# Clearing the value and stack buffers ahead of the first use of x, part of it on VectorE

## The chip, the cores and the metric

The kernel runs on all 8 cores of one Trainium2 chip. Each core computes one of the 8 sequences of the batch and no core talks to another. The metric is the device time in microseconds of the slowest core; less is better.

## What is computed

Each core has x of 512 positions by 128 channels in float32 and applies a retention layer and then an attention layer with a mixture of experts. Cut to what matters here:

```python
x = x + attn(layernorm(x))     # rotary, 16 heads of 8, causal with decay, group norm, Wo
x = x + ffn(layernorm(x))      # rms, causal softmax attention of 16 heads, then 4 gated experts

def layernorm(x, eps=1e-05):
    m, v = mean(x), var(x)     # over the 128 channels
    return (x - m) / sqrt(v + eps)
```

The first `layernorm` of x is where the change lies in time; everything else in the program comes after it.

## The kernel before, in words

The program is written engine by engine. A table of steps (`TABLE`) fixes one order, and each engine takes from it, in that order, the steps that it has work for (`take`). Engines wait for one another on semaphores alone. A step name has numbers behind it that say which tiles it works on; a tile is 128 positions by 128 channels.

The steps named below are these. `LN 0` and `LN 1` are the layer norm of tiles 0 and 1, and of tiles 2 and 3: VectorE (DVE) takes the statistics (`ln`, `moments`, L789 and L792) and adds the epsilon (`lead_v`, L798), GpSimd (POOL) raises the variance to the power -0.5 (`lead_root`, L1045, result `lead_y`), and DVE writes the normed rows `nat` (L801, one instruction for each tile). `XT 0` and `XT 1` are their transposes on TensorE (PE, L399), copied to `cT` by ScalarE (ACT, L647). `Q1 t` is the product of tile t with the weights of q, k and v (PE, L406), `RP t` the rotation of q and k (DVE, L812 to L815) with tables that arrive by DMA as `sb_rope`. `HI`, `LO` and `S1` split q and k into a high and a low part, store these in the buffers `stack_q` and `stack_k`, and transpose them for the scores `SC`. `WM n` are n products of zeros on PE whose result nobody reads (L624); `WM 37` stands first in PE's order and waits for `zeros`, which DVE clears (L1032).

Three sets of buffers are cleared on chip: `v1x` and `v2x`, in which values stand among zeros (in `v2x` with a column of ones for each head), and the unused columns of the two stacks (again with a column of ones in `stack_k`). POOL does this: `v1x` ahead of everything in the table, the stacks in step `CL 0`, and `v2x` in step `CL 1`. `stack_k`'s ones are waited for by PE at its first stacked transposes, `v2x`'s clear by ACT at its first copy of the second layer's values, and `v2x`'s ones by PE at its first weighing of them, once each. Loads of x, tables and weights are issued by SP and ACT at the start of the program.

Of the kernel before, what the change touches and what calls it, by code (L numbers as in the profile page):

```python
# [17 lines left out]
H, D = 16, 8  # L18
NT = T // 128
# [4 lines left out]
G = H // J  # L24
# [8 lines left out]
SW = 32  # L33
SHIFT = 3 * D
# [30 lines left out]


TABLE = """
WM 37, LN 0, CL 0, LN 1, XT 0, Q1 0, WM 1, Q1 1, XT 1, RP 0, HI 1 0 0, HI 1 1 0, V1 0, RP 1
LO 1 1 0, LO 1 0 0, HI 1 0 1, Q1 2, WM 1, QT 0, Q1 3, RP 2, HI 1 1 1, V1 1, LO 1 0 1, RP 3, S1 1 0, S1 0 0
CL 1, QT 1, ST 0, V1 2, LO 1 1 1, S1 0 1, HI 1 0 2, HI 1 1 2, ST 1, LO 1 0 2, V1 3, ST 2, LO 1 1 2, QT 2  # L70
SC 0 0, S1 1 1, SC 0 1, S1 0 3, S1 0 2, S1 1 2, SC 1 1, SC 1 0, RO 0, SC 2 0, SC 2 1, N1 0, S1 1 3, GV 0
GR 0, WM 1, GN 0, RO 1, SC 3 1, N1 1, GV 1, SC 3 0, GR 1, ON 0, GN 1, RO 2, WM 1, WO1 0
X1 0, ON 1, HN 0, RO 3, WO1 1, H 0, X1 1, N1 2, WM 1, GV 2, Q2 0, GR 2, HN 1, WQ 0
HV 0, GN 2, WM 10, H 1, HR 0, RM 0, Q2 1, HV 1, ON 2, HI 2 0 0, HI 2 1 0, LO 2 0 0, LO 2 1 0, HR 1
WQ 1, WO1 2, X1 2, S2 0 0, S2 1 0, RM 1, HI 2 0 1, WM 6, HN 2, MX 0 0 1, MX 0 0 0, MX 0 1 1, LO 2 0 1, H 2
HI 2 1 1, MX 0 1 0, Q2 2, Q2 3, S2 0 1, MT 0 0, LO 2 1 1, MT 0 1, SH 0 0, HV 2, WQ 2, HR 2, S2 1 1, RM 2
WM 11, MX 1 0 1, HI 2 1 2, SH 0 1, LO 2 1 2, WM 7, HI 2 0 2, LO 2 0 2, EX 0 0 0 0, EX 0 0 0 1, MX 1 0 0, EX 0 1 0 1, MX 1 1 1, S2 1 2
S2 0 2, EX 0 1 0 0, MX 1 1 0, Z 0, Z 1, S2 0 3, MT 1 0, SH 1 0, Z 2, MX 2 1 1, MT 1 1, S2 1 3, SH 1 1, MX 2 0 0
WM 5, EX 1 0 0 1, MX 2 0 1, EX 1 0 0 0, EX 1 1 0 1, PV 0 0 0, PV 0 1 0, OT 0, EX 1 1 0 0, MX 2 1 0, MT 2 0, PV 1 0 0, N2 0, SH 2 0
MX 3 0 1, MT 2 1, PV 1 1 0, OT 1, EX 2 0 1 0, EX 2 0 0 0, N2 1, EX 2 0 0 1, MX 3 1 0, AO 0, WM 4, SH 2 1, EX 2 0 1 1, EX 2 1 0 1  # L80
WM 3, WO2 0, Y 0, T2 0, EX 2 1 1 0, EX 2 1 1 1, T3 0, MX 3 0 0, PV 2 0 0, PV 2 0 1, XF 0, EX 2 1 0 0, MX 3 1 1, MT 3 0
L1 0, U0 0, G 0, MT 3 1, SH 3 0, D3 0, EX 3 0 1 0, EX 3 0 1 1, PV 2 1 0, SH 3 1, PV 2 1 1, OT 2, GT 0, N2 2
EX 3 1 1 0, U 0, H1 0, AO 1, EX 3 0 0 0, WM 2, WO2 1, EX 3 1 1 1, EX 3 0 0 1, EX 3 1 0 0, Y 1, GX 0, EX 3 1 0 1, T2 1
L2 0, T3 1, PV 3 0 0, PV 3 0 1, PV 3 1 0, PV 3 1 1, XF 1, U3 0, RT 0, OT 3, N2 3, L3 0, AO 2, D3 1
DA 0, WO2 2, Y 2, T2 2, U3 1, GT 1, L1 1, T3 2, DA 1, DB 0, L2 1, XF 2, U 1, G 1
G 2, GX 1, RT 1, D3 2, GT 2, U0 1, L1 2, U0 2, U 2, H1 1, L2 2, H1 2, U3 2, GX 2
RT 2, DA 2, DA 3, L3 1, L3 2, OUT 0, DB 1, DB 2, OUT 1, OUT 2
"""
ORDER = [(s.split()[0], *map(int, s.split()[1:])) for line in TABLE.strip().splitlines() for s in line.split(",") if s.strip()]

# [117 lines left out]
def build(nc, A):  # L208
# [3 lines left out]
    with ctx:  # L212
# [42 lines left out]
        v2x = sb("v2x", [128, NT, H * SW + 2 * D])  # L255
        stack = [sb(f"stack_{n}", [128, NT, H, SW]) for n in ("q", "k")]
# [7 lines left out]
        p = sb("p", [128, X * J * 2 * 128 * NT * (NT + 1) // 2])  # L264
# [502 lines left out]
        def _(dve):  # L767
            V = nc.vector
# [269 lines left out]
        @block.gpsimd  # L1038
        def _(pool):
            Q = nc.gpsimd  # L1040

            def root(var, v, y, done, n):

                pool.wait_ge(S[var], n)
                Q.tensor_tensor(y, v, mhalf[:].broadcast_to([128, y.shape[-1]]), ALU.pow).then_inc(S[done], 1)  # L1045

            def masked(t, pair):

                j = 2 * pair + 1
# [13 lines left out]

            def weighted_queries(h):

                pool.wait_ge(consts_made, 1)
                pool.wait_ge(S["raw2_ready"], NTH["Q2", chunk(h, SECOND)[-1]])
                rows = raw[:, part(SECOND, h), 0:C].rearrange("p t (h d) -> p t h d", d=D)
                Q.tensor_tensor(rows, rows, wqk[:].unsqueeze(1).unsqueeze(1).broadcast_to([128, SECOND[h][1], H, D]), ALU.mult)\
                    .then_inc(S["q2_weighted"], 1)  # L1070

            def normed(h):

                root("h_var", z_v[:, part(MID, h)], z_y[:, part(MID, h)], "z_root", NTH["X1", h])
# [117 lines left out]
```

## Time and profile before

| | us |
|---|---|
| median of 3 runs | 117.15 (116.83 to 117.5) |
| profiled execution, its own time | 117.98 |
| its span, slowest core (core 0) | 115.8 |
| spans of the 8 cores | 114.0 to 115.8 |
| busy on core 0: PE, DVE, ACT, POOL | 106.7, 82.2, 69.9, 40.1 |

The time of a run is that of its slowest core; the span is what the profiler sees between the first and the last instruction of a core, some 2 us less. A line such as L801 is a line of the program. Times in rows count from the start of that core's span. A wait for a semaphore shows as idle time before an instruction, with the instruction or DMA that ended it; xN says how many like instructions a row merges.

### The profile page before, as it was taken

The numbers are of one execution on the slowest core, as the hardware profiler recorded it, in microseconds if no ns is written. First come the engines' busy times: TensorE is split into PE (matmuls) and PEld (weight loads), VectorE is DVE, ScalarE is ACT, GpSimd is POOL, SyncE is SP. The second block draws the span as 40 slices with busy tenths as digits, with TensorE's granted clock in tenths as the row PEclk, the third lists the DMA queues.
The fourth block names the chain that finished last, engine by engine and source line by source line (L and its number), as shares of the span: only waits on it lengthen the run. The fifth ranks groups of instructions, "written<-read, shape, count | busy, mean of one in ns | idle before, by whom it ended". The sixth has DMA issues, their size and how long they took to land.

```text
span 115.8 us, 3216 instructions; the slowest of 8 cores (114.0 to 115.8 us)
## 1 busy us (share of the span) xinstructions
PE 106.7 (92%) x1216; PEld 83.7 (72%) x1216; DVE 82.2 (71%) x276; ACT 69.9 (60%) x176; POOL 40.1 (35%) x81
## 2 busy tenths in 40 slices
PE   6995799999986999899899999999999999999991
PEld 4662378887653857677587677687888979999991
DVE  0167999869788985699994979963460570988871
ACT  4001599988288517697369197599989933235220
POOL 7068102454131200247997023810347300523000
PEclk9999999999999589999999999999999999999999
DMA  1989940000000000000000000000000000010001
GB/s 27 285 214 325 301 164 6 3 0 6 0 3 0 6 0 0 3 0 3 8 3 6 1 1 0 6 0 7 1 0 6 0 6 0 0 45 0 6 0 48
DMA packets 2079, 4.31 MB, mean 37 GB/s; under 512 B 208, under 2 KB 1296, under 8 KB 1936
## 3 DMA queue, kind: packets, MB, share of 16 engines
q1 hardware_dynamic: 1920, 3.84, 11.7%
q8 instruction: 10, 0.16, 0.6%
q10 hardware_dynamic: 144, 0.26, 0.6%
q14 instruction: 5, 0.04, 0.1%
HBM read 3.81 MB, written 0.26 MB: 35 GB/s over the span
## 4 chain that ended last, share of the span: by engine, by line
PE 59%; DVE 19%; ACT 9%; POOL 4%; DMA 4%; issue 3%; DVEq 0%
PE bank L586 13%; PE bank L399 8%; PE bank L529 7%; PE bank L502 6%; PE bank L593 6%; PE bank L406 5%; DMA x_in<-x_dram 4%; PE bank L550 4%; DVE mneg L914 3%; PE bank L624 3%; DVE nat L801 3%; PE bank L444 2%; PE bank L510 2%; PE bank L462 2%; PE bank L507 2%
## 5 line engine op out<-in xcount | busy, mean ns | idle before, releaser
L914 DVE TENSOR_REDUCE mneg<-bank 128x1 f32<-128x384 f32 (+3 forms) x48 | 25.6, 593 | 4.2 <-PE bank L507 3.3
L717 ACT ACTIVATE p<-bank 128x512 f32<-128x512 f32 (+1 forms) x48 | 21.5, 540 | 3.5 <-PE bank L529 3.3
L1061 POOL TENSOR_SCALAR_AFFINE_SELECT p<-p 128x256 f32<-128x256 f32 x32 | 12.7, 414 | 20.5 <-ACT p L717 19.6
L624 PE MATMUL bank<-zeros 128*128 128x256 bf16 x90 | 15.7, 329 | 1.1 <-DVE zeros L1032 1.1
L743 ACT ACTIVATE p<-bank 128x256 f32<-128x256 f32 (+2 forms) x21 | 8.8, 433 | 12.3 <-PE bank L586 12.0
L624 PEld LDWEIGHTS bank<-zeros 128*128 128x128 bf16 x90 | 10.3, 118 | 4.6 <-DVE zeros L1032 1.1
L529 PEld LDWEIGHTS bank<-q_s,k_s 32*128 32x128 f32 x160 | 9.1, 185 | 3.3 <-issue 3.1
L529 PE MATMUL bank<-q_s,k_s 32*128 32x128 f32 x160 | 11.1, 283 | 0.3 <-DVE mneg L914 0.2
L586 PE MATMUL bank<-p,sb_experts 128*128 128x128 f32 (+1 forms) x60 | 10.1, 313 | 0.0
L502 PE MATMUL bank<-k_s,q_s 32*128 32x128 f32 (+3 forms) x64 | 9.1, 357 | 1.1 <-ACT k_s L673 0.6
L550 PE MATMUL bank<-p,v2x 128*32 128x128 f32 x320 | 10.0, 274 | 0.0
L586 PE MATMUL bank<-xfT,sb_experts 128*128 128x128 f32 (+1 forms) x54 | 9.2, 315 | 0.0
L550 PEld LDWEIGHTS bank<-p,v2x 128*32 128x32 f32 x320 | 8.4, 110 | 0.9 <-issue 0.3
L1052 POOL TENSOR_SCALAR_AFFINE_SELECT p<-p 128x512 f32<-128x512 f32 x8 | 5.0, 635 | 11.6 <-ACT p L678 11.6
L586 PEld LDWEIGHTS bank<-p,sb_experts 128*128 128x128 f32 x60 | 8.4, 192 | 0.4
L593 PE MATMUL bank<-sb_experts,p 128*128 128x96 f32 x64 | 7.9, 275 | 0.1
L586 PEld LDWEIGHTS bank<-xfT,sb_experts 128*128 128x128 f32 x54 | 7.5, 191 | 0.5
L998 DVE SCALAR_TENSOR_TENSOR x_in<-bank,wts,x_in 128x96 f32<-128x96 f32 x16 | 4.9, 316 | 4.1 <-PE bank L593 3.8
L593 PEld LDWEIGHTS bank<-sb_experts,p 128*128 128x128 f32 x64 | 7.5, 192 | 0.2 <-ACT p L743 0.2
L502 PEld LDWEIGHTS bank<-k_s,q_s 32*128 32x128 f32 x64 | 5.1, 187 | 3.0 <-issue 2.1
L647 ACT ACTIVATE cT<-bank 128x256 f32<-128x256 f32 x2 | 0.8, 384 | 9.4 <-PE bank L399 9.4
L399 PE MATMUL bank<-sb_first,nat 128*128 128x128 f32 x20 | 4.9, 295 | 1.5 <-DVE nat L801 1.0
(143 smaller groups left out, 201.5 us busy)
## 6 DMA issues: line engine op xcount, KB each, us to landing
sb_experts<-experts_dram SPq DMA_DIRECT2D x1, 1600.0 KB, 13.2
sb_rope<-rope_dram SPq DMA_DIRECT2D x2, 512.0 KB, 7.2
sb_third<-third_dram SPq DMA_DIRECT2D x1, 322.0 KB, 9.2
sb_second<-second_dram SPq DMA_DIRECT2D x1, 258.5 KB, 7.3
sb_first<-first_dram ACTq DMA_DIRECT2D x1, 256.0 KB, 4.3
x_in<-x_dram SPq DMA_DIRECT2D x2, 128.0 KB, 4.6
q_s<-mT SPq DMA_DIRECT2D x8, 4.0 KB
out_dram<-x_in SPq DMA_DIRECT2D x1, 128.0 KB, 1.9
```

Of the source, the lines that this page charges most:

```text
L399: last = P.transpose(dst[:, tile(i)], src, ident)
L406: last = P.matmul(dst[:, n * i:n * i + n], src, weights, start=True, stop=True, skip_group_check=True)
L502: P.matmul(out, qks[0][rows, 2 * x + a, tile(t)], qks[1][rows, 2 * x + a, 0:n], start=h == 1 or a == 0, stop=False, skip_group_check=True)
L529: last = P.matmul(dst[b][:, at:at + 128], qks[1][rows, 2 * x + a, tile(k)], qks[0][rows, 2 * x + a, tile(t)], start=True, stop=True, skip_ ...
L550: last = P.matmul(bank(("PO", t))[SW * j:SW * j + SW, 128 * x:128 * x + 128], v2x[:, k, at:at + SW], p2[t, x, kp][:, j, a, i, :], start=a ...
L586: last = P.matmul(dst[:, nt * m:nt * m + nt], w[weights][:, n * k + 128 * m:n * k + 128 * m + 128], src, start=k == 0, stop=k == len(sourc ...
L593: last = P.matmul(dst[:, n * CM:(n + 1) * CM], hid[:, k, tile(i)], w[f"dn{e}"][:, k * CM:(k + 1) * CM], start=k == 0, stop=k == 1, skip_gr ...
L624: P.matmul(banks[b][:, 0:TH], zeros[:, 0:128], zeros[:, 0:TH], start=True, stop=True, skip_group_check=True)
L717: A_(p2[t, x, kp][:, j].rearrange("p a k n -> p (a k n)"), src[:, 0:256 * len(keys(t, kp))], ACT.Exp, scale=float(D) ** -0.5).then_inc(S[" ...
L743: A_(hidden[c][dst][:, 0:blocks, :].rearrange("p m n -> p (m n)"), src[:, 0:128 * len(chunk(c)) * blocks], func, **affine)\
L914: V.tensor_reduce(out, scores, AX.X, ALU.max, negate=True).then_inc(S["max_read"], 1)
L1061: Q.affine_select(out=diag, in_=diag, compare_op=ALU.is_ge, fill=0.0, base=0, pattern=[[0, 2], [1, 128]], channel_multiplier=-1).then_inc( ...
```

## The change

The steps `CL 0` and `CL 1` leave the table, which is otherwise the same; its lines are only wrapped anew. The clear of the stacks goes to POOL's list ahead of the table, behind the clear of `v1x`. The clear of `v2x` and its ones go from POOL to DVE, ahead of the table, behind the clear of `zeros`.

```diff
-WM 37, LN 0, CL 0, LN 1, XT 0, Q1 0, WM 1, Q1 1, XT 1, RP 0, HI 1 0 0, HI 1 1 0, V1 0, RP 1
...
-CL 1, QT 1, ST 0, V1 2, LO 1 1 1, S1 0 1, HI 1 0 2, HI 1 1 2, ST 1, LO 1 0 2, V1 3, ST 2, LO 1 1 2, QT 2
...
+WM 37, LN 0, LN 1, XT 0, Q1 0, WM 1, Q1 1, XT 1, RP 0, HI 1 0 0, HI 1 1 0, V1 0, RP 1, LO 1 1 0
...
             V.memset(zeros[:], 0.0).then_inc(zeros_made, 1)
+            V.memset(v2x[:], 0.0).then_inc(v2_cleared, 1)
+            dve.wait_ge(v2_cleared, 1)
+            for t in range(NT):
+                ones = v2x[:, t, 2 * D:2 * D + H * SW].rearrange("p (h s) -> p h s", s=SW)[:, :, D:D + 1]
+                last = V.memset(ones, 1.0)
+            last.then_inc(v2_ones, 1)
             take(dve, {"LN": ln, "RP": rotate, "LO": low, "ST": states, "SC": masked, "GV": group_variance, "GN": group_norm,
...
-            def clear(what):
-                if what == 0:
-                    rows = [s[:].rearrange("p t h s -> p (t h) s") for s in stack]
-                    Q.memset(rows[0][:, :, SHIFT:SW], 0.0)
-                    Q.memset(rows[1][:, :, SHIFT:SW], 0.0).then_inc(stacks_cleared, 1)
-                    pool.wait_ge(stacks_cleared, 1)
-                    Q.memset(rows[1][:, :, SHIFT:SHIFT + 1], 1.0).then_inc(ones_set, 1)
-                else:
-                    Q.memset(v2x[:], 0.0).then_inc(v2_cleared, 1)
-                    pool.wait_ge(v2_cleared, 1)
-                    for t in range(NT):
-                        ones = v2x[:, t, 2 * D:2 * D + H * SW].rearrange("p (h s) -> p h s", s=SW)[:, :, D:D + 1]
-                        last = Q.memset(ones, 1.0)
-                    last.then_inc(v2_ones, 1)
...
             Q.memset(v1x[:], 0.0).then_inc(v1_cleared, 1)
-            take(pool, {"CL": clear, "LN": lead_root, "SC": masked, "EX": exponents, "WQ": weighted_queries, "Z": normed, "GX": gate_exponents,
+            rows = [s[:].rearrange("p t h s -> p (t h) s") for s in stack]
+            Q.memset(rows[0][:, :, SHIFT:SW], 0.0)
+            Q.memset(rows[1][:, :, SHIFT:SW], 0.0).then_inc(stacks_cleared, 1)
+            pool.wait_ge(stacks_cleared, 1)
+            Q.memset(rows[1][:, :, SHIFT:SHIFT + 1], 1.0).then_inc(ones_set, 1)
+            take(pool, {"LN": lead_root, "SC": masked, "EX": exponents, "WQ": weighted_queries, "Z": normed, "GX": gate_exponents,
```

POOL's instructions at the start of the program, from its clear of `v1x` to its first masking (AFFINE_SELECT), before:

```order
L1113 MEMSET v1x 128x2144
L1045 ISA
L1045 TENSOR_TENSOR lead_y<-lead_v,mhalf 128x2
L1096 MEMSET stack_q 128x64x8
L1097 MEMSET stack_k 128x64x8
L1099 MEMSET stack_k 128x64
L1045 TENSOR_TENSOR lead_y<-lead_v,mhalf 128x2
L1101 MEMSET v2x 128x2112
L1105 MEMSET v2x 128x16 x4
L1052 AFFINE_SELECT p<-p 128x512 x8
```

The same place of the changed kernel, whose line numbers are some 6 to 10 off those of before:

```order
L1104 MEMSET v1x 128x2144
L1106 MEMSET stack_q 128x64x8
L1107 MEMSET stack_k 128x64x8
L1109 MEMSET stack_k 128x64
L1051 ISA
L1051 TENSOR_TENSOR lead_y<-lead_v,mhalf 128x2 x2
L1058 AFFINE_SELECT p<-p 128x512 x8
```

The three clears of the stacks now stand ahead of the first root and of the ISA instruction before it, the two roots follow each other, and `v2x` is gone from POOL.

DVE's instructions at its start, up to the first statistics of x, as a difference:

```order
 L766 UNCONDITIONAL_BRANCH
 L1032 MEMSET zeros 128x128
+L1033 MEMSET v2x 128x2112
+L1037 MEMSET v2x 128x16 x4
 L789 BN_STATS stats<-x_in 128x6 x2
 L792 BN_AGGR mv<-stats 128x2 x2
```

Five instructions stand newly between `zeros` and the statistics. On PE and ACT the order is the same as before, and SP issues the same DMAs in the same order.

## Rows read from the trace of the kernel before

**Rows 1.** Spans and mean granted TensorE clock of three cores.

```profile
core 0: 115.8 us, clock 0.985
...
core 2: 114.0 us, clock 1.000
...
core 4: 114.5 us, clock 1.000
```

**Rows 2.** Timeline of POOL, core 0: start, duration, what, [idle before, releaser].

```profile
1.03 1.89 POOL L1113 MEMSET v1x<- 128x2144 f32 x1
6.38 0.71 POOL L1045 TENSOR_TENSOR lead_y<-lead_v,mhalf 128x2 f32<-128x2 f32 x1 [3.47 <-DVE lead_v L798]
7.04 0.52 POOL L1096 MEMSET stack_q<- 128x512 f32 x1
7.50 0.52 POOL L1097 MEMSET stack_k<- 128x512 f32 x1
...
9.77 1.86 POOL L1101 MEMSET v2x<- 128x2112 f32 x1
```

**Rows 3.** Timeline of DVE, core 0, up to the first rotation.

```profile
0.89 0.17 DVE L1032 MEMSET zeros<- 128x128 uint32 x1 [0.89 <-PEq L1179]
5.33 0.49 DVE L789 BATCH_NORM_STATS2 stats<-x_in 128x6 f32<-128x128 f32 x2 [4.28 <-DMA x_in<-x_dram]
...
7.12 1.04 DVE L801 TENSOR_SCALAR nat<-x_in,mv,lead_y 128x128 f32<-128x128 f32 x2 [0.82 <-POOL lead_y L1045]
...
9.86 1.92 DVE L801 TENSOR_SCALAR nat<-x_in,mv,lead_y 128x128 f32<-128x128 f32 x2 [0.82 <-POOL lead_y L1045]
11.70 0.47 DVE L812 TENSOR_TENSOR sq<-bank,sb_rope 128x128 f32<-128x128 f32 x2
```

**Rows 4.** Timeline of DVE, core 0, a later norm of two tiles.

```profile
40.61 0.60 DVE L880 TENSOR_SCALAR nat<-x,mv,h_y 128x128 f32<-128x128 f32 x2
```

**Rows 5.** Timeline of PE, core 0, warm-up to the second transposes.

```profile
1.11 7.10 PE L624 MATMUL bank<-zeros 128*128 128x256 bf16 x37 [1.11 <-DVE zeros L1032]
8.22 0.44 PE L399 MATMUL bank<-sb_first,nat 128*128 128x128 f32 x2
9.13 0.91 PE L406 MATMUL bank<-sb_first,cT 128*128 128x384 f32 x2 [0.47 <-ACT cT L647]
...
9.99 0.81 PE L406 MATMUL bank<-sb_first,cT 128*128 128x384 f32 x2
11.83 0.44 PE L399 MATMUL bank<-sb_first,nat 128*128 128x128 f32 x2 [1.03 <-DVE nat L801]
```

**Rows 6.** Timeline of PE, core 2, the same stretch.

```profile
1.11 6.16 PE L624 MATMUL bank<-zeros 128*128 128x256 bf16 x37 [1.11 <-DVE zeros L1032]
7.60 0.44 PE L399 MATMUL bank<-sb_first,nat 128*128 128x128 f32 x2 [0.33 <-DVE nat L801]
...
11.21 0.44 PE L399 MATMUL bank<-sb_first,nat 128*128 128x128 f32 x2 [1.03 <-DVE nat L801]
```

**Rows 7.** Timeline of PE, core 4, the second transposes.

```profile
11.72 0.44 PE L399 MATMUL bank<-sb_first,nat 128*128 128x128 f32 x2 [1.03 <-DVE nat L801]
```

**Rows 8.** Groups of DVE by line and shape, core 0: busy us, mean ns.

```profile
L812 DVE TENSOR_TENSOR sq<-bank,sb_rope 128x128 f32<-128x128 f32 x8 | 1.9, 279 | 0.0
...
L813 DVE TENSOR_TENSOR raw<-bank,sb_rope 128x256 f32<-128x256 f32 x4 | 1.6, 412 | 0.0
```

**Rows 9.** Timeline of DVE, core 2, the first statistics of x.

```profile
4.70 0.49 DVE L789 BATCH_NORM_STATS2 stats<-x_in 128x6 f32<-128x128 f32 x2 [3.65 <-DMA x_in<-x_dram]
```

**Rows 10.** The tile `sb_rope`: its loads, issue to landing.

```profile
L1134 SPq DMA_DIRECT2D sb_rope<-rope_dram x2: 432/446/459, 1.8 to 2.8; - x2
...
DMA to landing us min/median/max: 6.1/7.2/8.3
```

**Rows 11.** DMA queues, core 0, from 2.8 to 6.3 us: packets, MB, share.

```profile
q1 hardware_dynamic: 580, 0.64, 82.2%
q10 hardware_dynamic: 134, 0.24, 18.0%
```

More of the change, by code:

```diff
@@ L67 @@
 TABLE = """
-WM 37, LN 0, CL 0, LN 1, XT 0, Q1 0, WM 1, Q1 1, XT 1, RP 0, HI 1 0 0, HI 1 1 0, V1 0, RP 1
-LO 1 1 0, LO 1 0 0, HI 1 0 1, Q1 2, WM 1, QT 0, Q1 3, RP 2, HI 1 1 1, V1 1, LO 1 0 1, RP 3, S1 1 0, S1 0 0
-CL 1, QT 1, ST 0, V1 2, LO 1 1 1, S1 0 1, HI 1 0 2, HI 1 1 2, ST 1, LO 1 0 2, V1 3, ST 2, LO 1 1 2, QT 2
-SC 0 0, S1 1 1, SC 0 1, S1 0 3, S1 0 2, S1 1 2, SC 1 1, SC 1 0, RO 0, SC 2 0, SC 2 1, N1 0, S1 1 3, GV 0
-GR 0, WM 1, GN 0, RO 1, SC 3 1, N1 1, GV 1, SC 3 0, GR 1, ON 0, GN 1, RO 2, WM 1, WO1 0
@@ L73 @@
[L73 to L87, printed above, removed]
+WM 37, LN 0, LN 1, XT 0, Q1 0, WM 1, Q1 1, XT 1, RP 0, HI 1 0 0, HI 1 1 0, V1 0, RP 1, LO 1 1 0
@@ new lines @@
+LO 1 0 0, HI 1 0 1, Q1 2, WM 1, QT 0, Q1 3, RP 2, HI 1 1 1, V1 1, LO 1 0 1, RP 3, S1 1 0, S1 0 0, QT 1
+ST 0, V1 2, LO 1 1 1, S1 0 1, HI 1 0 2, HI 1 1 2, ST 1, LO 1 0 2, V1 3, ST 2, LO 1 1 2, QT 2, SC 0 0, S1 1 1
+SC 0 1, S1 0 3, S1 0 2, S1 1 2, SC 1 1, SC 1 0, RO 0, SC 2 0, SC 2 1, N1 0, S1 1 3, GV 0, GR 0, WM 1
+GN 0, RO 1, SC 3 1, N1 1, GV 1, SC 3 0, GR 1, ON 0, GN 1, RO 2, WM 1, WO1 0, X1 0, ON 1
+HN 0, RO 3, WO1 1, H 0, X1 1, N1 2, WM 1, GV 2, Q2 0, GR 2, HN 1, WQ 0, HV 0, GN 2
+WM 10, H 1, HR 0, RM 0, Q2 1, HV 1, ON 2, HI 2 0 0, HI 2 1 0, LO 2 0 0, LO 2 1 0, HR 1, WQ 1, WO1 2
@@ new lines @@
+X1 2, S2 0 0, S2 1 0, RM 1, HI 2 0 1, WM 6, HN 2, MX 0 0 1, MX 0 0 0, MX 0 1 1, LO 2 0 1, H 2, HI 2 1 1, MX 0 1 0
+Q2 2, Q2 3, S2 0 1, MT 0 0, LO 2 1 1, MT 0 1, SH 0 0, HV 2, WQ 2, HR 2, S2 1 1, RM 2, WM 11, MX 1 0 1
+HI 2 1 2, SH 0 1, LO 2 1 2, WM 7, HI 2 0 2, LO 2 0 2, EX 0 0 0 0, EX 0 0 0 1, MX 1 0 0, EX 0 1 0 1, MX 1 1 1, S2 1 2, S2 0 2, EX 0 1 0 0
+MX 1 1 0, Z 0, Z 1, S2 0 3, MT 1 0, SH 1 0, Z 2, MX 2 1 1, MT 1 1, S2 1 3, SH 1 1, MX 2 0 0, WM 5, EX 1 0 0 1
+MX 2 0 1, EX 1 0 0 0, EX 1 1 0 1, PV 0 0 0, PV 0 1 0, OT 0, EX 1 1 0 0, MX 2 1 0, MT 2 0, PV 1 0 0, N2 0, SH 2 0, MX 3 0 1, MT 2 1
@@ new lines @@
+PV 1 1 0, OT 1, EX 2 0 1 0, EX 2 0 0 0, N2 1, EX 2 0 0 1, MX 3 1 0, AO 0, WM 4, SH 2 1, EX 2 0 1 1, EX 2 1 0 1, WM 3, WO2 0
+Y 0, T2 0, EX 2 1 1 0, EX 2 1 1 1, T3 0, MX 3 0 0, PV 2 0 0, PV 2 0 1, XF 0, EX 2 1 0 0, MX 3 1 1, MT 3 0, L1 0, U0 0
+G 0, MT 3 1, SH 3 0, D3 0, EX 3 0 1 0, EX 3 0 1 1, PV 2 1 0, SH 3 1, PV 2 1 1, OT 2, GT 0, N2 2, EX 3 1 1 0, U 0
+H1 0, AO 1, EX 3 0 0 0, WM 2, WO2 1, EX 3 1 1 1, EX 3 0 0 1, EX 3 1 0 0, Y 1, GX 0, EX 3 1 0 1, T2 1, L2 0, T3 1
+PV 3 0 0, PV 3 0 1, PV 3 1 0, PV 3 1 1, XF 1, U3 0, RT 0, OT 3, N2 3, L3 0, AO 2, D3 1, DA 0, WO2 2
@@ L88 @@
+Y 2, T2 2, U3 1, GT 1, L1 1, T3 2, DA 1, DB 0, L2 1, XF 2, U 1, G 1, G 2, GX 1
+RT 1, D3 2, GT 2, U0 1, L1 2, U0 2, U 2, H1 1, L2 2, H1 2, U3 2, GX 2, RT 2, DA 2
+DA 3, L3 1, L3 2, OUT 0, DB 1, DB 2, OUT 1, OUT 2
 """
```

## The prediction

> **What bounds the kernel now.** I read the cores first. The slowest core sets the time: core 0 with 115.8 us of span [rows 1]. Its execution took 117.98 us, so 2.2 us lie around the span; the median of the three runs shown is 117.15, 0.8 below this execution. The sum is made in the profiled execution and its result taken off the median.
>
> Next I read the stretch that the change touches, engine by engine. GpSimd (POOL) clears `v1x` from 1.03 to 2.92 and is then idle until the first variance comes, at 6.38 [rows 2]. Only then does it clear the stacks (from 7.04 on), and `v2x` at 9.77 to 11.63. VectorE (DVE) is idle from 1.06 until x lands at 5.33 [rows 3]. Then it normalises two pairs of tiles (L801, `nat`), and here is the odd thing: one form, two instructions each time, took 1.04 us for the first pair and 1.92 for the second [rows 3]. The same form, two instructions, with two per-partition scalars as well, takes 0.60 us later in the program (L880), where POOL does nothing [rows 4]. The first pair runs while POOL clears the stacks, and ends at 8.16, after the second stack's clear ended at 8.02. The second pair starts 0.09 us after the clear of `v2x` and ends 0.15 us after it (9.86 + 1.92 = 11.78 against 9.77 + 1.86 = 11.63) [rows 2, 3]. So I read it as VectorE held until POOL's clear is through.
>
> Who waits for it? On TensorE (PE) the transposes `XT 1` start at 11.83 after 1.03 us of idle time whose releaser is L801 [rows 5]; the rotation of the first tile starts on DVE at 11.70, when L801 is through [rows 3]. Both begin the long dependent part of the program. That the start carries to the end shows between cores: core 2 starts `XT 1` at 11.21 and ends at 114.0, core 4 at 11.72 and ends at 114.5, both at the full granted clock [rows 1, 6, 7].
>
> **The sum, step by step.** (1) First pair of L801: 1.04 becomes 0.60, so the norm of tiles 0 and 1 ends at 7.72 instead of 8.16 on core 0. (2) Second pair: the stretch from the end of one norm to the start of the next (statistics, variance, POOL's root) is 9.86 - 8.16 = 1.70 and I leave it as it is, so the second norm starts at 9.42 and ends at 10.02 instead of 11.78. On DVE that is 0.44 + 1.32 = 1.76 us.
>
> PE can't take all of it. On core 0 the 37 warm-up products end at 8.21 [rows 5], later than 7.72, so `XT 0` stays at 8.22 and step (1) gives PE nothing there. `Q1 0` then ends at 10.04 and `Q1 1` at 10.80 as before. `XT 1` finds its rows ready (10.02) and starts at 10.80: 1.03 us earlier, just the idle time of its row. The rotation on DVE starts when `Q1 0` is through, at 10.05: 1.65 us earlier. What follows needs both: the scores wait for stacked transposes that stand behind `XT 1` and `Q1 2`, `Q1 3` in PE's order, so PE's 1.03 is what counts; a PE wait or two on DVE may vanish beside it. I take 1.1 for core 0.
>
> On core 2 the warm-up ends at 7.27, and `XT 0` waits 0.33 us more for L801 [rows 6]. Its first norm would end 0.44 us earlier, so the 0.33 goes too: 0.33 + 1.03 = 1.36. A core whose warm-up ends still earlier gets at most 0.44 + 1.03 = 1.47. So a slowest core gains 1.03 to 1.5; I take 1.2, nearer to core 0, since a core with a late warm-up is likelier to be last. In the profiled execution that is 117.98 - 1.2 = 116.8, and for the median 117.15 - 1.2 = 115.95, rounded 115.9.
>
> **What the added work costs.** DVE clears `v2x` now, 2112 elements, after `zeros` at 1.06. No row of before has that clear on DVE. From above: two tensor operations of 128 and 256 columns took 279 and 412 ns [rows 8], so 1.04 ns per column and 0.15 fixed, which gives 2.3 us; scaling the 412 by columns alone, 2112/256, gives 3.4. From below: POOL's own rate, 1.89 us for 2144 [rows 2]. I take 2.3, the two rows of DVE's own form, and four small fills of ones at no more than 0.17 each (the duration of `zeros`), 0.7. So DVE is through by 4.1. The work that hides it is the flight of x: 5.33 on core 0, 4.70 on core 2 [rows 3, 9]. Cost zero, with 0.6 us to spare on core 2; with the 3.4 us it ends at 5.2 and core 2's first statistics come 0.5 us late, core 0's not at all. Behind that clear on DVE stand exactly these statistics, and for them POOL's root and L801 wait.
>
> POOL's three stack clears (0.52 each for the two long ones, and a column of ones) move into the gap from 2.92, so they end at about 4.2, and POOL is wanted only at 6.38. Cost zero; cover 2.1 us on core 0. In the old place they stood between POOL's two roots, inside the 1.70 us that I leave as they are; so I count no gain from that. `v2x` leaves POOL; it had nothing else to do before the masks. ACT and PE, which wait once for the cleared tensors, find them ready earlier. The program's DMAs and SP's queue are unchanged. The next candidate to be late is the table of the rotation: its two loads land 6.1 and 8.3 us after their issues, at 1.78 and 2.76 [rows 10], so at 7.9 and 11.1, in whichever order the two figures belong; they are wanted at 10.05 (first rotation) and about 12.5 (third rotation, two rotations of 1.2 us later). Even the later figure for the first load, 10.1, is just in time. Not late.
>
> **A step that speaks against it.** The order shows an ISA instruction ahead of POOL's first power operation; it moves with that operation behind the stack clears, so its work would begin at about 4.2 instead of 2.9. The rows bound what hides in it. On core 0 the gap is 2.92 to 6.38, 3.46 us, and the root then took 0.71 [rows 2]. In the stretch from 2.8 to 6.3 only two DMA queues moved anything, both of kind hardware_dynamic, none of kind instruction [rows 11], so I see no code being fetched. Up to which price does it cost nothing? 6.38 - 4.2 = 2.2 us. At the bound of 3.46 the root would be 1.3 late, the first norm would end at 9.0, `XT 0` would start 0.8 late, and `XT 1`, 2.58 us behind it, at 11.6: still 0.2 early. By the Trainium skill (GPSIMD Engine Reference, section Instruction dispatch) the first call of a freshly loaded kernel pays an invisible load of about 6 us. The rows exclude 6 us from that start, since the root began 3.46 us after it.
>
> **Rivals.** (A) As summed: 115.9, from 115.3 to 116.4. Chance 0.77.
>
> (B) The DVE clear itself needs what POOL's clears hold, as L801 did. For it: L801's rows. Against it: `zeros` on DVE took 0.17 at 0.89, just ahead of `v1x` at 1.03 and so no clear of any length; it says little. Then DVE waits from 1.06 to 4.2, clears until 6.5 and fills until 7.2. The first statistics come 1.9 late on core 0, the first norm ends at 9.6, `XT 0` starts 1.4 late, `XT 1` at 12.2: 0.4 slower, 117.2 to 117.5, with core 2's early x gone. Without a wait in the fills it is even, 117.1. Chance 0.08. By the Trainium skill (SBUF — State Buffer, section Who interferes with whom) a DVE instruction with at most one SBUF input outside the two-port modes does not contend with GpSimd; no row of before shows a long clear on DVE that would bear this out.
>
> (C) Slower: POOL's code for the power operation is fetched after the last clear. Place: the ISA instruction. It decides from the price where `XT 1` comes at 11.83 again: the root at 7.9, so 3.7 us from 4.2. The row's bound, 3.46, stands just below. At 6 us, an estimate by the page named above, the root would come at 10.2, the first norm would end at 11.5 and `XT 1` would start at 14.1, 2.3 us late: 119.4. Chance 0.05.
>
> (D) L801 was not held by POOL's clears but by something that stays, so the pairs remain at 1.04 and 1.92: 117.15. Against it: the ends agree within 0.15 us with those of the clears. Chance 0.05.
>
> (E) The gain is there, but the slowest core loses it to the clock. Core 0 ran at a mean 0.985 of the granted clock, core 4 at 1.000; core 0 was 1.3 us longer though its `XT 1` was only 0.11 later, so the clock cost 1.2 us [rows 1, 5, 7]. If that now meets the slowest core in every run, and did not before, the gain is eaten: 117.1. Chance 0.05.
>
> **How the numbers follow.** About 0.5% (0.6 us) is what a measurement of this kernel tells from no change. Faster by more: nearly all of A and a little of C at its cheap end, 0.79. Within: B's lower half, D, E, and the thin end of A, 0.15. Slower: B's upper half and C, 0.06. The range: A's own is 115.3 to 116.4; widened below for cores that gain the whole 1.76 (115.2) and above into B, D and E to 117.0, it leaves out less than 2 in 10.
>
> **What the profile after would show.** Both pairs of L801 at about 0.60 us; `XT 1` at about 10.8 without idle time before it, or with a little; the rotation's start some 1.6 us earlier; DVE's clear of `v2x` 1.9 to 3.4 us long, ended before 4.7; POOL's root still within 0.1 us of its variance. I am wrong if DVE's clear lasts until x has landed, if the root starts late behind its variance, if L801 stays long, or if `XT 1` moves and the span does not.

## The result, and the profile after

The changed kernel took 115.87 us, the median of 13 runs (115.37 to 116.83), beside 117.70 for 13 runs of the kernel before on the same chip (116.83 to 118.53). The ratio is 0.9864, with a 95% interval of 0.9828 to 0.990, so the gain is 1.2 to 2.0 us. It was timed a second time as an experiment below: 0.9886 (0.9849 to 0.9923). In some executions, whatever the kernel, the cores of one die show a lower granted clock than the other's and the time is longer; the ratios leave these out, which leaves two of eight executions for the changed kernel with five more fills.

The forecast of 115.9 met the time. Two of its terms were wrong all the same, and their errors point in opposite directions. Its base helped, too: it took the gain off 117.15, the median of three runs, where 13 runs gave 117.70.

The profiled execution of the changed kernel took 116.62 us. Spans and granted clocks of three of its cores:

```profile
core 3: 113.1 us, clock 0.995
...
core 5: 113.1 us, clock 1.000
...
core 7: 114.9 us, clock 0.984
```

VectorE on core 7, the slowest, from its first instruction to the first rotation; it answers to [rows 3]:

```profile
0.89 0.17 DVE L1032 MEMSET zeros<- 128x128 uint32 x1 [0.89 <-PEq L1175]
1.44 1.82 DVE L1033 MEMSET v2x<- 128x2112 f32 x1 [0.39 <-issue]
3.34 0.16 DVE L1037 MEMSET v2x<- 128x16 f32 x4
5.34 0.49 DVE L789 BATCH_NORM_STATS2 stats<-x_in 128x6 f32<-128x128 f32 x2 [1.84 <-DMA x_in<-x_dram]
...
7.13 0.60 DVE L801 TENSOR_SCALAR nat<-x_in,mv,lead_y 128x128 f32<-128x128 f32 x2 [0.82 <-POOL lead_y L1051]
...
9.43 0.60 DVE L801 TENSOR_SCALAR nat<-x_in,mv,lead_y 128x128 f32<-128x128 f32 x2 [0.82 <-POOL lead_y L1051]
9.95 0.48 DVE L812 TENSOR_TENSOR sq<-bank,sb_rope 128x128 f32<-128x128 f32 x2
```

Both pairs of L801 now take 0.60 us, where they took 1.04 and 1.92. The clear of `v2x` runs from 1.44 to 3.26 and the fills end at 3.50, 1.84 us before x is there. x lands at a different time on each core and in each execution, so from here on a time is counted from the first statistics (L789) of its own core. The first rotation (L812) came 11.70 - 5.33 = 6.37 us after them, and now comes 9.95 - 5.34 = 4.61 after: 1.76 earlier.

POOL on the same core, which answers to [rows 2]. The root starts 0.08 us after its variance on DVE, as before, although the stacks' clears now stand ahead of it:

```profile
1.03 1.88 POOL L1104 MEMSET v1x<- 128x2144 f32 x1
2.85 0.52 POOL L1106 MEMSET stack_q<- 128x512 f32 x1
...
6.39 0.71 POOL L1051 TENSOR_TENSOR lead_y<-lead_v,mhalf 128x2 f32<-128x2 f32 x1 [2.28 <-DVE lead_v L798]
```

PE on core 7, which answers to [rows 5]. The second pair of transposes (`XT 1`) starts at 10.21, that is 4.87 us after the first statistics. On core 0 before it was 11.83 - 5.33 = 6.50:

```profile
1.11 6.28 PE L624 MATMUL bank<-zeros 128*128 128x256 bf16 x37 [1.11 <-DVE zeros L1032]
7.79 0.44 PE L399 MATMUL bank<-sb_first,nat 128*128 128x128 f32 x2 [0.41 <-DVE nat L801]
...
10.21 0.38 PE L399 MATMUL bank<-sb_first,nat 128*128 128x128 f32 x2
```

Now the other end of the program. The first fence is DVE on core 4 of the kernel before, first statistics and the last two instructions of L998; the second is the same on core 5 of the changed kernel. Both cores ran at the full clock.

```profile
5.21 0.49 DVE L789 BATCH_NORM_STATS2 stats<-x_in 128x6 f32<-128x128 f32 x2 [4.16 <-DMA x_in<-x_dram]
...
111.48 0.32 DVE L998 SCALAR_TENSOR_TENSOR x_in<-bank,wts,x_in 128x96 f32<-128x96 f32 x1 [0.44 <-PE bank L593]
112.22 0.32 DVE L998 SCALAR_TENSOR_TENSOR x_in<-bank,wts,x_in 128x96 f32<-128x96 f32 x1 [0.42 <-PE bank L593]
```

```profile
5.28 0.49 DVE L789 BATCH_NORM_STATS2 stats<-x_in 128x6 f32<-128x128 f32 x2 [1.78 <-DMA x_in<-x_dram]
...
109.62 0.32 DVE L998 SCALAR_TENSOR_TENSOR x_in<-bank,wts,x_in 128x96 f32<-128x96 f32 x1 [0.43 <-PE bank L593]
110.71 0.32 DVE L998 SCALAR_TENSOR_TENSOR x_in<-bank,wts,x_in 128x96 f32<-128x96 f32 x1 [0.77 <-PE bank L593]
```

From these rows the gain can be followed to the end. Counted from the first statistics, the next-to-last L998 moved from 106.27 to 104.34, so the early gain reached that far and 0.17 more. But the last one stands 1.09 us behind it instead of 0.74: an idle stretch of 0.77 where there was one of 0.42. And from the last L998 to the end of the span it is 113.1 - 110.71 = 2.39 us instead of 114.5 - 112.22 = 2.28. So 1.76 + 0.17 - 0.35 - 0.11 = 1.47, which is the difference of the spans counted from the first statistics (114.5 - 5.21 = 109.29 and 113.1 - 5.28 = 107.82). All eight cores show the 1.09. The row names PE as what ended the wait, but PE was not later than before. Its last products, on core 4 before and then on core 5 of the changed kernel:

```profile
110.79 1.32 PE L593 MATMUL bank<-sb_experts,p 128*128 128x96 f32 x8
```

```profile
108.93 1.32 PE L593 MATMUL bank<-sb_experts,p 128*128 128x96 f32 x8
```

They end at 112.11 and at 110.25 (ends on PE are modelled). The last L998 follows 0.11 us behind them before, and 0.46 us in the changed kernel, so the added 0.35 lies behind PE's work, at DVE. This wait at the end is what the prediction didn't have; the experiments ask where it comes from.

### The profile page after: what moved, and what is told of

The parts are those of the page before. It is cut to its first block, busy times and chain, and to the rows that moved or that the text cites. A ratio compares the mean times of both kernels' runs of the same rounds, so it can differ in the third digit from the quotient of the medians.

```text
span 114.9 us, 3216 instructions; the slowest of 8 cores (112.9 to 114.9 us)
## 1 busy us (share of the span) xinstructions
PE 105.9 (92%) x1216; PEld 83.5 (73%) x1216; DVE 82.5 (72%) x281; ACT 70.1 (61%) x176; POOL 37.9 (33%) x76
## 3 DMA queue, kind: packets, MB, share of 16 engines
q1 hardware_dynamic: 1920, 3.84, 11.7%
## 4 chain that ended last, share of the span: by engine, by line
PE 63%; DVE 16%; ACT 8%; POOL 4%; DMA 4%; issue 3%; DVEq 0%
PE bank L586 13%; PE bank L399 8%; PE bank L529 7%; PE bank L593 6%; PE bank L502 6%; PE bank L406 6%; DMA x_in<-x_dram 4%; PE bank L550 4%; PE bank L444 3%; DVE mneg L914 3%; PE bank L462 3%; PE bank L624 3%; PE bank L510 2%; PE bank L507 2%; POOL gl L1090 1%
## 5 line engine op out<-in xcount | busy, mean ns | idle before, releaser
L624 PE MATMUL bank<-zeros 128*128 128x256 bf16 x90 | 14.9, 315 | 1.1 <-DVE zeros L1032 1.1
L998 DVE SCALAR_TENSOR_TENSOR x_in<-bank,wts,x_in 128x96 f32<-128x96 f32 x16 | 4.9, 316 | 4.4 <-PE bank L593 4.1
L847 DVE TENSOR_TENSOR p<-bank,sb_second 128x512 f32<-128x512 f32 x8 | 5.2, 682 | 0.8 <-PE bank L444 0.8
L399 PE MATMUL bank<-sb_first,nat 128*128 128x128 f32 x20 | 4.9, 292 | 0.8 <-DVE nat L801 0.4
```

The lines of the kernel that those rows point to most:

```text
L399: last = P.transpose(dst[:, tile(i)], src, ident)
L624: P.matmul(banks[b][:, 0:TH], zeros[:, 0:128], zeros[:, 0:TH], start=True, stop=True, skip_group_check=True)
```

## The experiments

Ratios are to the kernel before on the same chip, with 95% intervals. Each row is one kernel; "rotation" and "`XT 1`" are the starts of L812 and of the second transposes, "span" the end of the core, all counted from the first statistics of the core in the profiled execution. A range goes over the cores; for the span, over those whose mean clock was 0.99 or more. "Last two" is the distance of the last two L998.

| kernel | ratio | L801 pairs | rotation | `XT 1` | last two | span |
|---|---|---|---|---|---|---|
| before | 1 | 1.04, 1.92 | 6.37 | 6.50 | 0.74 | 109.2 to 109.3 |
| changed | 0.9864 | 0.60, 0.60 | 4.61 to 4.81 | 4.87 to 5.28 | 1.09 | 107.8 to 108.4 |
| stacks ahead alone | 0.9932 (0.9898 to 0.9966) | 0.60, 1.92 | 5.93 | 6.07 | 0.74 | 108.6 to 108.8 |
| values ahead alone | 0.9898 (0.9858 to 0.9939) | 1.04, 0.60 | 5.05 to 5.51 | 5.31 to 5.99 | 1.11 | 108.3 to 108.8 |
| ones in one fill | 0.9864 (0.9817 to 0.9911) | 0.60, 0.60 | 4.61 to 5.35 | 4.87 to 5.83 | 0.74 | 107.6 to 108.3 |
| five fills added to before | 1.0029 (0.9994 to 1.0064) | 1.04, 1.92 | 6.37 | 6.50 | 1.09 | 109.6 to 109.9 |
| five fills added to changed | 0.9865 (0.978 to 0.995) | 0.60, 0.60 | 4.61 to 5.12 | 4.87 to 5.60 | 0.74 | 107.3 to 107.8 |
| 33 warm-up products | 0.9824 (0.9753 to 0.9895) | 0.60, 0.60 | 4.61 to 5.11 | 4.87 to 5.50 | 0.74 | 107.5 to 108.0 |
| 29 warm-up products | 0.9872 (0.9822 to 0.9921) | 0.60, 0.60 | 4.61 | 4.87 | 0.74 | 107.5 to 107.6 |
| all clears on POOL | 0.9899 (0.985 to 0.9949) | 0.60, 0.60 | 4.61 to 5.22 | 4.87 to 5.53 | 0.74 | 107.4 to 108.0 |
| a clear more on POOL | 1.0255 (1.0204 to 1.0306) | 1.04, 3.87 | 8.32 | 8.45 | 0.74 | 111.2 |

**The two halves.** The first kernel is the one before, with the stacks alone moved ahead and `CL 0` taken out of the table; the second has `v2x` alone moved ahead on DVE, and `CL 1` taken out.

```diff
-WM 37, LN 0, CL 0, LN 1, XT 0, Q1 0, WM 1, ...
+WM 37, LN 0, LN 1, XT 0, Q1 0, WM 1, ...
...
+            clear(0)
             take(pool, {"CL": clear, "LN": lead_root, ...
```

> Only the clear of the stacks moves ahead; v2x stays on GpSimd in its old place. Theory (VectorE is held by GpSimd's clears, so each clear costs the norm beside it): the first pair of L801 falls from 1.04 to 0.60 us, the second stays near 1.9, since the clear of v2x still follows the second root. Gain of 0.44 us, 0.4%, less on a core whose warm-up on TensorE ends late; no late wait before the last L998, since VectorE's program has its old length. Rival (something other than the clears made L801 long): both pairs as before, no gain.

> Only the clear of v2x and its ones move, to VectorE ahead of the table; the stacks are cleared in their old place. Theory: the first pair of L801 stays at 1.04 us, the second falls from 1.92 to 0.60; VectorE gains 1.32 us at its first rotation. If the five more instructions of VectorE cost 0.35 us before the last L998, as the changed kernel's trace suggests, and some 0.2 in the last store, the time falls by 0.8 us (0.7%). Rival (no such cost, the loss at the end comes from something else that the change moved, such as the earlier arrival at the end): 1.3 us.

DVE on core 3 of the first of them, and then of the second:

```profile
4.41 0.49 DVE L789 BATCH_NORM_STATS2 stats<-x_in 128x6 f32<-128x128 f32 x2 [3.36 <-DMA x_in<-x_dram]
...
6.21 0.60 DVE L801 TENSOR_SCALAR nat<-x_in,mv,lead_y 128x128 f32<-128x128 f32 x2 [0.82 <-POOL lead_y L1045]
...
8.51 1.92 DVE L801 TENSOR_SCALAR nat<-x_in,mv,lead_y 128x128 f32<-128x128 f32 x2 [0.82 <-POOL lead_y L1045]
10.35 0.47 DVE L812 TENSOR_TENSOR sq<-bank,sb_rope 128x128 f32<-128x128 f32 x2
```

```profile
5.52 0.49 DVE L789 BATCH_NORM_STATS2 stats<-x_in 128x6 f32<-128x128 f32 x2 [2.03 <-DMA x_in<-x_dram]
...
7.32 1.05 DVE L801 TENSOR_SCALAR nat<-x_in,mv,lead_y 128x128 f32<-128x128 f32 x2 [0.82 <-POOL lead_y L1051]
...
10.05 0.60 DVE L801 TENSOR_SCALAR nat<-x_in,mv,lead_y 128x128 f32<-128x128 f32 x2 [0.82 <-POOL lead_y L1051]
10.57 0.48 DVE L812 TENSOR_TENSOR sq<-bank,sb_rope 128x128 f32<-128x128 f32 x2
```

Each half shortens its own pair and leaves the other as it was. The rotation comes 0.44 us earlier by the stacks and 6.37 - 5.05 = 1.32 by `v2x`, together the 1.76 of the whole change. The second half also shows the late last L998, the first half doesn't; so the wait at the end came with the work on DVE. The time of the second half, 1.2 us less (0.7 to 1.7), doesn't decide between the 0.8 and the 1.3 named ahead of it; its trace does.

**The wait at the end.** The next two vary the number of instructions on DVE. One is the changed kernel with its four fills of ones as a single instruction. In the other, five fills of a scratch tile that nothing reads are added to the kernel before, so that DVE has as many instructions as in the changed kernel and POOL does what it did before.

```diff
-            for t in range(NT):
-                ones = v2x[:, t, 2 * D:2 * D + H * SW].rearrange("p (h s) -> p h s", s=SW)[:, :, D:D + 1]
-                last = V.memset(ones, 1.0)
-            last.then_inc(v2_ones, 1)
+            ones = v2x[:, :, 2 * D:2 * D + H * SW].rearrange("p t (h s) -> p t h s", s=SW)[:, :, :, D:D + 1]
+            V.memset(ones, 1.0).then_inc(v2_ones, 1)
```

```diff
+        pad = sb("pad", [128, 80])
...
+            for i in range(5):
+                V.memset(pad[:, 16 * i:16 * i + 16], 1.0)
```

> The changed kernel with the ones of v2x filled by one instruction instead of four, so VectorE has 3 instructions fewer. Theory (the last instruction of VectorE waits because its program grew by five): the wait of 0.4 us before the last L998 goes, the last two L998 stand 0.74 us apart as before the change, and the time is 0.35 to 0.5 us below the changed kernel, 1.7 to 1.8 below the kernel before (ratio 0.985). Rival (the wait comes from the earlier or otherwise shifted end of the program): the two stay 1.09 us apart and the time is that of the changed kernel.

> The kernel before with five small fills of a scratch tile on VectorE behind zeros, which nothing reads; all clears as before. They lie under the flight of x. Theory (length of VectorE's program): the last two L998 come 1.09 us apart instead of 0.74, and the time is 0.35 to 0.55 us above the kernel before (0.4%), with the start of the program unchanged. Rival: the end as before, no difference.

The last two L998 of the kernel with one fill (core 5), and of the kernel before with five fills added (core 3, where the line is L999):

```profile
109.22 0.32 DVE L998 SCALAR_TENSOR_TENSOR x_in<-bank,wts,x_in 128x96 f32<-128x96 f32 x1 [0.44 <-PE bank L593]
109.96 0.32 DVE L998 SCALAR_TENSOR_TENSOR x_in<-bank,wts,x_in 128x96 f32<-128x96 f32 x1 [0.42 <-PE bank L593]
```

```profile
110.71 0.32 DVE L999 SCALAR_TENSOR_TENSOR x_in<-bank,wts,x_in 128x96 f32<-128x96 f32 x1 [0.43 <-PE bank L594]
111.80 0.32 DVE L999 SCALAR_TENSOR_TENSOR x_in<-bank,wts,x_in 128x96 f32<-128x96 f32 x1 [0.77 <-PE bank L594]
```

Three instructions fewer and the wait is gone; five fills without any use, in a kernel that otherwise is the one before, and it is there. The median of the padded kernel is 0.3% up, which by itself is not resolved, but its trace is plain: 1.09 instead of 0.74. So neither the clear of `v2x` nor what it touches makes the wait; the number of DVE's instructions does.

The same five fills put into the changed kernel, ten instructions more than before, tell a price per instruction from a place in the program:

> The changed kernel with five more small fills of a scratch tile on VectorE, so its program is ten instructions longer than before instead of five. Theory (one wait at a fixed place of VectorE's program, behind as many instructions as always): the wait of 0.4 us now falls five instructions ahead of the last L998, in a place where VectorE waits for TensorE anyway; the last two L998 are 0.74 us apart again and the time is that of e3_ones_at_once or up to 0.2 above, although the program is longer. Rival (the wait grows with the length or stays at the last instruction): 1.09 us or more apart, the time 0.3 us or more above the changed kernel.

DVE on core 1 of it:

```profile
109.22 0.32 DVE L999 SCALAR_TENSOR_TENSOR x_in<-bank,wts,x_in 128x96 f32<-128x96 f32 x1 [0.44 <-PE bank L594]
109.96 0.32 DVE L999 SCALAR_TENSOR_TENSOR x_in<-bank,wts,x_in 128x96 f32<-128x96 f32 x1 [0.42 <-PE bank L594]
```

With more instructions the wait is gone again, the cores with a mean clock of 0.99 or more end 107.3 to 107.8 us after their first statistics, and the ratio is 0.9865 (0.978 to 0.995). It is a matter of which instruction stands where the wait falls. What falls there could be a fetch of instructions. The queue q14, of kind instruction, over the last 4.1 us, on core 4 before, then on core 5 of the changed kernel, then on core 1 of the kernel with ten more (packets, MB, share):

```profile
q14 instruction: 1, 0.01, 0.6%
```

```profile
q14 instruction: 2, 0.02, 1.6%
```

```profile
q14 instruction: 2, 0.02, 1.2%
```

One more packet lies in the last stretch of the changed kernel, but also of the kernel with ten more instructions, which has no wait there. On core 5 of the changed kernel the first of its two packets starts between 110.55 and 110.71. From 110.55 to 111.3 it is the only one of its queue:

```profile
q14 instruction: 1, 0.01, 5.0%
```

That share of 16 engines over 0.75 us makes 0.6 us, so it lands after 111.1, and the last L998 started at 110.71. DVE did not wait for this packet to land. What holds DVE there stays open; shown is that it moves with the number of instructions.

**The warm-up.** On a core where x comes early, the 37 warm-up products are now what `XT 0` waits for. These kernels take the one fill of ones and 33 or 29 products:

```diff
-WM 37, LN 0, LN 1, XT 0, Q1 0, ...
+WM 29, LN 0, LN 1, XT 0, Q1 0, ...
```

> The kernel of e3_ones_at_once with 33 instead of 37 warm-up products ahead of the first transposes. Theory (with the norm shorter, the warm-up now decides XT 0 on cores where it ends late): four products at 0.11 to 0.21 us each end 0.4 to 0.85 us earlier; on a core where XT 0 starts more than 2.46 us after x's arrival it falls back to 2.46, and such cores gain 0.2 to 0.7; the time 0.1 to 0.4 us below e3_ones_at_once. Rival (a shorter warm-up leaves TensorE idle before its clock is up, so the products that follow run slower): slower by up to 1 us.

> The same with 29 warm-up products. Theory of the warm-up as the bound: nothing more than with 33, since XT 0 can't start before the norm of x; equal to e5_warm33 within 0.2 us. Rival (the clock): more cores with long first products than with 33, time up by 0.3 to 1 us.

PE on core 4 of the kernel with one fill and 37 products, then of the second timing of the one with 29:

```profile
1.11 6.93 PE L624 MATMUL bank<-zeros 128*128 128x256 bf16 x37 [1.11 <-DVE zeros L1032]
7.88 0.38 PE L399 MATMUL bank<-sb_first,nat 128*128 128x128 f32 x2
```

```profile
1.11 6.16 PE L624 MATMUL bank<-zeros 128*128 128x256 bf16 x29 [1.11 <-DVE zeros L1032]
7.46 0.44 PE L399 MATMUL bank<-sb_first,nat 128*128 128x128 f32 x2 [0.20 <-DVE nat L801]
...
9.88 0.38 PE L399 MATMUL bank<-sb_first,nat 128*128 128x128 f32 x2
```

With 37 products `XT 0` follows the warm-up without a gap; with 29 it waits for L801. `XT 1` then comes 4.87 us after the first statistics on all eight cores, the spans counted from there are 107.5 to 107.6, and in the two profiled executions no core's mean clock was below 0.998; other executions of this kernel have cores at 0.985. With 33 products some early cores were still held (`XT 1` at 5.47 to 5.50). Its ratio is 0.9824 (0.9753 to 0.9895), which the time can't tell from the others.

**All clears on POOL, ahead of the table.** This asks whether POOL's code costs anything when its cover is gone: `v2x` and its ones are cleared on POOL behind the stacks.

```diff
             Q.memset(rows[1][:, :, SHIFT:SHIFT + 1], 1.0).then_inc(ones_set, 1)
+            Q.memset(v2x[:], 0.0).then_inc(v2_cleared, 1)
+            pool.wait_ge(v2_cleared, 1)
+            for t in range(NT):
+                ones = v2x[:, t, 2 * D:2 * D + H * SW].rearrange("p (h s) -> p h s", s=SW)[:, :, D:D + 1]
+                last = Q.memset(ones, 1.0)
+            last.then_inc(v2_ones, 1)
```

> All clears stay on GpSimd, but ahead of the table: v1x, the stacks, v2x and its ones; VectorE's program has its old length. GpSimd would be through at 4.1 + 1.86 + 0.25 = 6.2 us, with the ISA instruction and the first root behind. Theory (what hides at the ISA instruction costs nothing that shows): the root starts at 6.3 or at its variance, whichever is later; cores whose x is early lose up to 0.8 us, late ones nothing; pairs of L801 at 0.60, the last two L998 0.74 us apart; time as the changed kernel or up to 0.3 below it. Rival (a load of code between the ISA instruction and the first root): the root starts later than 6.3 by that load on every core, at most 2.9 us as the kernel before bounds it, and the time rises by as much.

POOL on core 2, where x was early:

```profile
3.99 1.88 POOL L1104 MEMSET v2x<- 128x2112 f32 x1
...
5.92 0.25 POOL L1108 MEMSET v2x<- 128x16 f32 x4
6.20 0.71 POOL L1045 TENSOR_TENSOR lead_y<-lead_v,mhalf 128x2 f32<-128x2 f32 x1
```

The fills end at 6.17 and the root starts at 6.20, right behind them. Whatever stands ahead of the first power operation hides less than 0.05 us. The small operation on DVE before the root (L798), which ran while POOL cleared `v2x`, took 0.53 us instead of 0.17 (5.36 to 5.89) and ended with that clear, at 5.87: held, like L801. Since POOL is through only at 6.17, a core with an early x loses there: the rotation on core 2 comes 9.77 - 4.55 = 5.22 us after the statistics, on core 7, with x at 5.43, again 4.61.

**A clear more on POOL.** The kernel before, with a clear of 2048 columns of a scratch tile that nothing reads behind that of `v2x`, lengthens the suspected hold and gives no other engine more work.

```diff
                     Q.memset(v2x[:], 0.0).then_inc(v2_cleared, 1)
+                    Q.memset(pad[:], 0.0)
                     pool.wait_ge(v2_cleared, 1)
```

> The kernel before with a second clear, of 2048 columns of a scratch tile that nothing reads, right behind the clear of v2x on GpSimd in its old place. Theory (VectorE's norm is held until GpSimd's clears that follow each other are through): the second pair of L801 grows by the clear's 1.8 us, from 1.92 to 3.7, the first rotation starts 1.8 us later and the time rises by 1.8 us (1.5%). Rival (held by the one clear alone, with a turn between two of them): the pair stays near 1.9 to 2.2 and the time as before. Rival (not held by clears at all): no change.

POOL and DVE on core 0:

```profile
9.78 1.86 POOL L1102 MEMSET v2x<- 128x2112 f32 x1
11.58 1.81 POOL L1103 MEMSET pad<- 128x2048 f32 x1
13.32 0.27 POOL L1107 MEMSET v2x<- 128x16 f32 x4
```

```profile
9.87 3.87 DVE L802 TENSOR_SCALAR nat<-x_in,mv,lead_y 128x128 f32<-128x128 f32 x2 [0.82 <-POOL lead_y L1046]
13.66 0.47 DVE L813 TENSOR_TENSOR sq<-bank,sb_rope 128x128 f32<-128x128 f32 x2
```

The pair grew by 1.95 us and ended at 13.74, when POOL was through with everything, not in between its instructions. In the kernel before, POOL waits for a semaphore ahead of its fills (11.69 to 11.96), and there the pair ended at 11.78, ahead of their end. The median rose by 3.0 us (120.22 beside 117.28). The hold explains 1.9 of that: core 5, at full clock, ends 111.2 us after its first statistics instead of 109.3. The rest is the clock. Stretches of 8 us on core 0 of this kernel (us, busy time of PE, PEld, DVE, ACT and POOL with instructions, clock, DMA):

```profile
8.00:16.00 8.00, 3.84 (x11) 1.84 (x12) 7.04 (x17) 1.66 (x5) 4.73 (x9) 0.80 0.94 314
16.00:24.00 8.00, 7.92 (x52) 6.17 (x51) 6.40 (x23) 5.81 (x16) 0.59 (x1) 0.77 0.01 4
```

PE was busy for 3.84 of the 8 us in which it waited for L802, and its granted clock was 0.80 there and 0.77 after, a mix of the levels 2.4 and 1.2 GHz, while core 0 of the kernel before stood at 1.00 in both stretches. Seven of the eight cores show a mean clock of 0.971 to 0.984. Core 5 waited as long (PE busy for 4.08 of the 8 us) and kept 1.00, so the wait doesn't bring the lower clock every time. On seven of eight cores the longer hold cost more than its length.

**Once more.** The changed kernel, the one with one fill, and the one with one fill and 29 products, timed together:

> The changed kernel once more, beside the two that follow, on one chip. From the sum of before (1.76 us on VectorE, 0.35 to 0.6 given back at the end): 1.2 to 1.45 us below the kernel before, ratio 0.988 to 0.990.

> e3_ones_at_once once more. Theory (without the wait at the end): 0.2 to 0.5 us below e10_after_again; ratio to the kernel before 0.985. Rival: equal to e10_after_again within 0.1 us.

> e5_warm29 once more. Theory (warm-up out of the way on every core): 0 to 0.3 us below e11_ones_again, ratio 0.983 to 0.985, with the second transposes 4.87 us behind x's first statistics on every core. Rival (clock up later with fewer products): above e11_ones_again by 0.3 us or more.

They took 115.63 us (0.9886, 0.9849 to 0.9923), 115.13 (0.9854, 0.9801 to 0.9906) and 115.12 (0.9844, 0.9802 to 0.9887), beside 117.22. The last two L998 are 1.09, 0.74 and 0.74 apart, and the spans from the first statistics are 107.9 to 108.5, 107.5 to 108.3 and 107.5 to 107.6. The two variants end 0.3 and 0.6 us earlier in the trace, on the mean of these cores, and are 0.5 us lower in the median, but the intervals of the ratios overlap, so by time alone it isn't settled that they beat the changed kernel.

## Why the prediction came out

**VectorE held by POOL's clears, pairs to 0.60 and 0.60, 1.76 us on DVE: right.** The pairs and the rotation came out to the hundredth, the halves gave 0.44 and 1.32 each by itself, and a clear of 1.81 us more lengthened the hold by 1.95, with the fills behind it. By the Trainium skill (SBUF — State Buffer, section Who interferes with whom) `tensor_scalar` is one of the operations that can take the port pair which VectorE shares with GpSimd, and whoever comes second is blocked, not slowed. The trace agrees: 0.60 us alone, 3.87 through two clears.

**"PE's 1.03 is what counts", so 1.03 to 1.5 for a slowest core: missed.** This step fixed core 0's warm-up at its end of 8.21. The length of the warm-up differs by core and execution (7.10 and 6.16 us in [rows 5, 6]); in the changed kernel it took 6.28 on the slowest core and ended at 7.39, before the norm. `XT 1` gained 6.50 - 4.87 = 1.63 us on seven of eight cores. Only core 3, where x came at 4.69, was still held by the warm-up. Its PE, where `XT 1` comes 9.97 - 4.69 = 5.28 after the statistics, a gain of 1.22:

```profile
1.11 6.67 PE L624 MATMUL bank<-zeros 128*128 128x256 bf16 x37 [1.11 <-DVE zeros L1032]
7.62 0.38 PE L399 MATMUL bank<-sb_first,nat 128*128 128x128 f32 x2
...
9.97 0.38 PE L399 MATMUL bank<-sb_first,nat 128*128 128x128 f32 x2
```

The bound of 1.47 was too low too. It took the end of `Q1 1` as the start of `XT 1`, and ends of rows on PE are modelled: the two starts of L399 stand 2.42 us apart now, not 2.58. Deeper in the program it is the rotation's gain that arrives, which the step gave up for PE's smaller figure. With one fill and 29 products the next-to-last L998 comes 104.50 us after the statistics instead of 106.27, 1.77 earlier. And on cores 4 and 7 of the kernel with one fill and 37 products, held by the warm-up, the rotation gained 1.27 and 1.02, `XT 1` 0.92 and 0.67, and the next-to-last L998 1.20 and 0.96.

**"Cost zero" for the work added to DVE: missed.** The clear itself was hidden as forecast, and shorter (1.82 us, not 2.3; even the bound from below, POOL's rate, was above it). What the step didn't have is a price for the number of instructions: the five added ones put a wait of 0.35 us before the last L998 and 0.1 to 0.4 into the tail. No row of before showed it, since it falls 105 us behind the edit. It is a term that was missing, not one that was mis-sized. The number of instructions is shown as its cause by three kernels; the mechanism behind it is open.

So the forecast's 1.2 stands beside terms that as measured make 1.76 + 0.17 - 0.35 - 0.11 = 1.47 on core 5, and 0.9 to 1.5 on the cores whose mean clock was 0.99 or more. The 0.17 appears about 16 us after the statistics, where a pair of L847 and the wait behind it became shorter. It is not the clears' doing: core 7 of the kernel before has it already (next-to-last L998 at 106.10), so has the one with five fills that nothing reads (106.13), and the ones with one fill have it not. The trace gives no cause for it. The forecast owed its closeness to luck: a gain taken too small, a cost left out, and a base 0.55 us below the longer series. Off 117.70 the same 1.2 would have given 116.5.

**The rivals.** B, the clear on DVE held like L801: out, 1.82 us beside POOL's 1.88 of `v1x`, which was 1.89 before. By the same section of the Trainium skill (SBUF — State Buffer, Who interferes with whom) an instruction with at most one SBUF input outside the two-port modes doesn't contend; the trace now bears it out. C, code fetched ahead of the root: out, the root starts 0.08 us after its variance and, with no cover at all, 0.03 after the fills. The 6 us that the Trainium skill states for the first call of a freshly loaded kernel (GPSIMD Engine Reference, section Instruction dispatch) does not show in this program; the measurement decides. D, L801 held by something else: out by both halves. E, a slowest core that loses by the clock: it is there, but on both sides. Core 7 of the changed kernel, at a mean clock of 0.984, ends 114.9 - 5.34 = 109.56 after its statistics, 1.7 us behind core 5. Core 0 before was 1.2 behind core 4 (110.47 beside 109.29) [rows 1], so in this pair of executions the slowest core gained only 0.9. Over all runs neither kernel has clearly more of them: a core with a mean clock of 0.985 or less was last in 7 of 13 executions of the changed kernel and 6 of 12 of its second timing, and in 11 of 17 of the kernel before beside the latter.

## What to carry to other kernels

An instruction of VectorE that takes two or three times as long as the same form elsewhere, with its end at the end of a GpSimd clear, is waiting, though no idle time stands before it; move the clear to where it holds up nothing on VectorE; here the whole excess came back at the rotation. Follow such a gain to the last instruction, counted from an event on the same core, since a few instructions added at the start can bring a wait at the very end, and merging them can take it away. A bound from one core's warm-up or one core's clock is a bound for that core alone.

## What the runs showed of the hardware

- A float32 clear on VectorE took 1.82 us for 2112 elements, and `zeros` (uint32) 0.17 for 128, so (1.82 - 0.17) / (2112 - 128) = 0.83 ns per element, where tensor operations took 1.04 [rows 8]. By the Trainium skill (VectorE: DVE Perf Modes, section Zero memsets can be issued as uint32 (trn2)) a clear takes one cycle per element; with that page's clock of 0.96 GHz that makes 2.2 us, an estimate. The measured 1.82 decides.
- DVE was held through two GpSimd clears that follow one another, and the fills behind them (3.87 us), not released in between.
- Five instructions added at the start of DVE's program put 0.35 us before its last instruction, some 105 us later; with two or ten added it is not there.
- Before DVE's clear of `v2x` stand 0.39 us of "issue", right behind `zeros` (clear at 1.44) and also with five small fills between the two (clear at 1.56). No run here tells why.
